# Building blocks three slots earlier in a three-pass graph kernel, with groups of 24 and 30 tiles

### What does this kernel compute?

```python
h = jnp.maximum(_layernorm(x), 0.0)
# layer 0, twice: segment_sum((h @ W)[src] * edge_weight[:, None], dst)
out = _graph_conv(h, W1, src, dst, edge_weight, n)
out = _graph_conv(out, W2, src, dst, edge_weight, n)
x = x + out
h = jnp.maximum(_layernorm(x), 0.0)
S = h[src]
msgs = where(rel == r, relu(relu(S @ W[r].T + b[r]) @ W[r].T + b[r]), msgs)   # r = 0, 1
agg = segment_sum(msgs, dst)
i, f, g, o = split(agg @ W_ih.T + b_ih + b_hh, 4)
c = sigmoid(i) * tanh(g);  hn = sigmoid(o) * tanh(c)
x = x + (relu(relu(hn @ W1.T + b1) @ W2.T + b2) @ W3.T + b3)
```

### What does the change do?

The five clears of the first block's place are issued by ScalarE before the choice of the path. The wait for the weights, and the bias spreading, turning and joining of weights, which stood together in slot 0, are spread over slots 0, 1 and 2. Building of the first pass begins at slot -2 and the first product at slot 6. The small groups have 24 tiles and windows of 216 columns, the large ones 30 tiles; the third pass gathers 83 quads, and the chunk work of the slot that is gone stands in `last_chunks`.

```diff
-PASS_QUADS = (59, 59, 84)
+PASS_QUADS = (59, 59, 83)
-SMALL, LARGE = 25, 28
+SMALL, LARGE = 24, 30
-GROUP_WINDOW = (224, 224, 224, 224, 256, 256)
+GROUP_WINDOW = (216, 216, 216, 216, 256, 256)
...
-BUILDS = (Building(0, 1, 8, 0, None, 0), Building(0, 9, 9, 1, None, 1), Building(0, 18, 9, 2, None, 0),
-          Building(0, 27, 9, 3, None, 1), Building(0, 36, 9, 4, None, 0), Building(0, 45, 8, 5, None, 1),
+BUILDS = (Building(0, -2, 8, 0, None, 0), Building(0, 6, 9, 1, None, 1), Building(0, 15, 9, 2, None, 0),
+          Building(0, 24, 9, 3, None, 1), Building(0, 33, 9, 4, None, 0), Building(0, 42, 9, 5, None, 1),
           Building(2, -4, 9, 4, 0, 1), Building(2, 5, 12, 5, 0, 0), Building(2, 23, 15, 4, 1, 1),
...
-CLEARS = ((0, 0, 1), (0, 4, 5), (0, 15, 4), (0, 24, 4), (0, 33, 4), (0, 42, 4), (1, 43, 5), (1, 51, 5), (2, 21, 2),
+CLEARS = (None, (0, 3, 3), (0, 12, 4), (0, 21, 4), (0, 30, 4), (0, 39, 4), (1, 43, 5), (1, 51, 5), (2, 21, 2),
...
-PRODUCTS = (Product(0, 9, 9, 0, 0), Product(0, 18, 9, 1, 1), Product(0, 27, 9, 0, 2), Product(0, 36, 9, 1, 3),
-            Product(0, 45, 8, 0, 4), Product(0, 53, 6, 1, 5),
+PRODUCTS = (Product(0, 6, 9, 0, 0), Product(0, 15, 9, 1, 1), Product(0, 24, 9, 0, 2), Product(0, 33, 9, 1, 3),
+            Product(0, 42, 9, 0, 4), Product(0, 51, 7, 1, 5),
...
-STARTS[0].update({20: 15, 28: 16, 40: 17, 44: 18, 48: 19, 56: 20, 57: 21, 59: 22, 60: 23, 61: 24, 62: 14})
+STARTS[0].update({16: 15, 24: 16, 36: 17, 40: 18, 44: 19, 52: 20, 56: 21, 59: 22, 60: 23, 61: 24, 62: 14})
...
+WEIGHT_SLOTS = (0, 1, 2)
...   SyncE: when the first kept block is stored
-                    if n in (1, 3, 6, 9):
-                        keep_part((1, 3, 6, 9).index(n))
+                    if n in (0, 3, 6, 9):
+                        keep_part((0, 3, 6, 9).index(n))
...   VectorE, last chunks of the third pass
+                    result(a - 1, ORDER[2][a - 1])
                     cell_state(a, c)
...   VectorE, first pass
                         build_block(0, 0)
+                        split_sources()
+                        for j in range(AHEAD):
+                            operands(j)
+                        for q in range(-BEFORE, 0):
+                            build_steps(0, q)
...
-                        if p == 0 and q == 0:
-                            split_sources()
-                            for j in range(AHEAD):
-                                operands(j)
...   ScalarE, ahead of the choice of the path
+            for piece in range(PIECES):
+                clear_piece(BUILDS[0].place, piece)
...
-            act.wait_ge(weights_in, 16 * WEIGHTS)
             with act.If(disordered == 0):
...
-                        if p == 0 and q == 0:
-                            spread_bias()
-                            copy_weights()
+                        if p == 0 and q in WEIGHT_SLOTS:
+                            (spread_bias, copy_turned_weights, copy_joined_weights)[WEIGHT_SLOTS.index(q)]()
...   TensorE, last chunks of the third pass
-                    gate_product(a, c, 2)
+                    gate_product(a, c, 1, ORDER[2][a - 1])
+                    mlp_third(a - 1, ORDER[2][a - 1])
+                    gate_product(a, c, 2, ORDER[2][a - 1])
                     complete(2, d)
...   TensorE, products
                         if m == 0:
+                            if n == 0:
+                                pe.wait_ge(group_hidden, GROUPS)
+                                pe.wait_ge(group_scaled, sum(SHARES))
...   TensorE, slots
                         multiply_quad(p, q)
-                        if p == 0 and q == 0:
-                            pe.wait_ge(weights_in, 16 * WEIGHTS)
-                            pe.wait_ge(group_hidden, GROUPS)
-                            pe.wait_ge(group_scaled, sum(SHARES))
-                            spread_bias()
-                            join_weights()
+                        if p == 0 and q in WEIGHT_SLOTS:
+                            (spread_bias, turn_weights, join_weights)[WEIGHT_SLOTS.index(q)]()
```

More of the change, by code:

```diff
@@ L364, in unit_column @@
         def unit_column(p, u):
-            return u if unit_rows(p, u) == P else UNITS
+            return UNITS if p < 2 and unit_rows(p, u) < P else u
         def landed(p, q):
@@ L747, in _ @@
             w = GROUP_WINDOW
-            limits = ((PASS_QUADS[2] * QUAD - BLOCK, (BOTH[2] + 1) * P - WIDE, ALU.is_gt),
+            limits = (((PASS_UNITS[2] - 1) * BLOCK, (BOTH[2] + 1) * P - WIDE, ALU.is_gt),
                       (t[0], 14 * P, ALU.is_lt), (t[0], (BOTH[0] + 1) * P - 1, ALU.is_gt),
@@ L1120, in _ @@
                 gate_bias()
+                dve.wait_ge(group_cleared, PIECES)
                 for w in range(CHUNKS):
@@ L1172, in _, with clear_piece @@
             act.wait_ge(const_made, 3)
+            def clear_piece(place, piece):
+                nc.scalar.activation(parts[place][:, piece * PIECE:(piece + 1) * PIECE, :],
+                                     zeros[:].rearrange("p k n -> p (k n)").unsqueeze(1)
+                                     .to_broadcast([P, PIECE, WINDOW]), ACT.Copy).then_inc(group_cleared, 1)
+            for piece in range(PIECES):
+                clear_piece(BUILDS[0].place, piece)
             def copy_unit(p, u, q):
@@ L1187, in clear_part @@
             def clear_part(p, q):
-                for u, (own, first, slots) in enumerate(CLEARS):
+                for u, (own, first, slots) in enumerate(CLEARS[1:], 1):
                     for piece in share(first, slots, q, PIECES) if own == p else ():
@@ L1196, in clear_part @@
                                 act.wait_ge(part_stored[KEPT.index(v)], 16)
-                        nc.scalar.activation(parts[place][:, piece * PIECE:(piece + 1) * PIECE, :],
-                                             zeros[:].rearrange("p k n -> p (k n)").unsqueeze(1)
-                                             .to_broadcast([P, PIECE, WINDOW]), ACT.Copy).then_inc(group_cleared, 1)
+                        clear_piece(place, piece)
             def spread_bias():
+                act.wait_ge(weights_in, 16 * WEIGHTS)
                 act.wait_ge(rel_bias_spread, 1)
@@ L1205, in spread_bias, with copy_turned_weights @@
                 nc.scalar.activation(b3_all[:, :], ps_b[0][:, 0:D], ACT.Copy).then_inc(rel_bias_ready, 1)
-            def copy_weights():
+            def copy_turned_weights():
                 act.wait_ge(weights_turned, 1)
@@ L1211, in copy_weights, with copy_joined_weights @@
                     .then_inc(weights_copied, 1)
+            def copy_joined_weights():
                 act.wait_ge(weights_joined, 1)
@@ L1341, in last_chunks @@
                     c, d = ORDER[2][a], ORDER[2][b]
+                    gate(a, c, 0)
                     gate(a, c, 1)
@@ L1387, in _ @@
                         spread_bias()
-                        copy_weights()
+                        copy_turned_weights()
+                        copy_joined_weights()
                     for c in range(CHUNKS):
@@ L1446, in spread_bias @@
             def spread_bias():
+                pe.wait_ge(weights_in, 16 * WEIGHTS)
                 nc.tensor.matmul(ps_c[0][:, :], ones[0:1, :], b_rel_r[0:1, :], start=True, stop=True)
@@ L1449, in spread_bias, with turn_weights @@
                     .then_inc(rel_bias_spread, 1)
-            def join_weights():
+            def turn_weights():
                 pe.wait_ge(rel_bias_ready, 1)
@@ L1458, in join_weights @@
                 last.then_inc(weights_turned, 1)
+            def join_weights():
                 pe.wait_ge(weights_copied, 1)
@@ L1739, in _ @@
                         spread_bias()
+                        turn_weights()
                         join_weights()
```

### What did one profiled run look like?

How to read it: one execution, slowest core, us unless ns; L and a number is a source line. 1 busy time by engine, 2 the same in 40 slices (tenths; PEclk the granted TensorE clock), 3 DMA queues, 4 the chain that set the end, 5 groups by cost and what they waited for, 6 DMA issues and landing times.

```text
span 1129.7 us, 15991 instructions
## 1 busy us (share of the span) xinstructions
PE 933.8 (83%) x5426; PEld 692.5 (61%) x5426; DVE 503.1 (45%) x1608; ACT 266.7 (24%) x601; POOL 788.2 (70%) x826
## 2 busy tenths in 40 slices
PE   0477998998997999999999787797888489867767
PEld 0236776776775677888888563465566267645435
DVE  7394676667622222323233449553355345212221
ACT  4220312212001022333334640021213011111223
POOL 3777777777743777777776717777777777777771
PEclk9998999999998999999999998899899789998888
DMA  8536556464325655675643426333333733333431
GB/s 270 175 111 209 158 169 214 116 216 119 112 85 182 179 150 156 188 231 170 185 126 117 136 71 209 106 103 112 113 103 112 220 104 113 113 115 103 122 114 45
DMA packets 96924, 162.46 MB, mean 144 GB/s; under 512 B 15495, under 2 KB 70470, under 8 KB 96711
## 3 DMA queue, kind: packets, MB, share of 16 engines
q0 software_dynamic: 38784, 105.96, 32.2%
q1 hardware_dynamic: 58055, 55.42, 15.5%
HBM read 133.77 MB, written 27.55 MB: 143 GB/s over the span
## 4 chain that ended last, share of the span: by engine, by line
PE 72%; DVE 12%; issue 9%; ACT 3%; DVEq 1%; DMA 1%; SPq 1%; ACTq 0%
PE dense_ps L1681 29%; PE build_ps L1650 11%; PE quad_ps L1428 8%; PE window_ps L1441 3%; DVE part L1030 3%; PE ps_a L1488 2%; DVE keyed L1019 2%; PE ps_a L1538 2%; PE ps_c L1522 2%; PE ps_c L1538 2%; PE ps_b L1538 2%; PE ps_a L1522 2%; PE ps_c L1511 2%; PE ps_b L1511 2%; PE ps_a L1548 1%
## 5 line engine op out<-in xcount | busy, mean ns | idle before, releaser
L648 POOL DMA_INDIRECT rows<-table_messages,msg_idx x336 | 326.8, 973 | 124.4 <-issue 100.8
L648 POOL DMA_INDIRECT rows<-table_mid,src_idx x236 | 225.0, 954 | 99.7 <-issue 69.8
L648 POOL DMA_INDIRECT rows<-table_hidden,src_idx x236 | 227.0, 962 | 86.6 <-issue 85.1
L1681 PE MATMUL dense_ps<-part,front 128*128 128x256 f32 (+1 forms) x1000 | 234.0, 381 | 7.9 <-issue 7.9
L1030 DVE TENSOR_TENSOR part<-build_ps,part 128x300 f32 x268 | 124.7, 465 | 212.6 <-PE build_ps L1650 192.5
L1681 PEld LDWEIGHTS dense_ps<-part,front 128*128 128x128 f32 x1000 | 191.4, 196 | 38.4 <-issue 19.3
L1428 PE MATMUL quad_ps<-rows,sel 128*32 128x256 f32 x1616 | 134.8, 403 | 95.3 <-issue 57.7
L1650 PE MATMUL build_ps<-keyed,lo_hot 128*128 128x300 f32 x536 | 187.5, 453 | 14.8 <-DVE part L1030 12.3
L892 DVE TENSOR_TENSOR acc<-window_ps,acc 128x192 f32 x102 | 35.9, 352 | 329.4 <-PE window_ps L1441 329.1
L1650 PEld LDWEIGHTS build_ps<-keyed,lo_hot 128*128 128x128 f32 x536 | 95.4, 197 | 72.8 <-issue 35.5
L1179 ACT ACTIVATE spread_rows<-quad_ps 128x256 f32<-128x256 f32 x102 | 39.1, 383 | 399.7 <-PE quad_ps L1428 379.9
(11 more groups left out here) (213 smaller groups left out, 894.9 us busy)
## 6 DMA issues: line engine op xcount, KB each, us to landing
kept_parts<-part SPq DMA_DIRECT2D x4, 2800.0 KB, 14.3
part<-kept_parts SPq DMA_DIRECT2D x20, 560.0 KB, 7.8
front<-table_messages SPq DMA_DIRECT2D x2, 3072.0 KB
table_messages<-out_rows SPq DMA_DIRECT2D x23, 256.0 KB
rows<-table_messages,msg_idx POOLq DMA_INDIRECT x336
rows<-table_hidden,src_idx POOLq DMA_INDIRECT x236
rows<-table_mid,src_idx POOLq DMA_INDIRECT x236
front<-x SPq DMA_DIRECT2D x5, 640.0 KB, 7.9
```

Source lines behind the costliest of these rows:

```text
L648: pool.indirect_dma_start(rows[:, slot, s, :], None, table[p][:, :], bass.IndirectOffsetOnAxis(ap=index, axis=0))\
L1681: last = nc.tensor.matmul(dense_ps[:, k * WINDOW:k * WINDOW + w], table_rows[:, c, k * P:(k + 1) * P], parts[own.place][:, c, 0:w], start= ...
```

### How fast was the old version?

| | |
|---|---|
| time, median of 3 runs | 1132.64 us (1129.28 to 1133.33) |
| profiled execution: time, span | 1131.56 us, 1129.7 us |
| PE (TensorE matmul) busy | 933.8 us (83%) |
| POOL (GpSimd) busy | 788.2 us (70%) |
| DVE (VectorE) busy | 503.1 us (45%) |
| ACT (ScalarE) busy | 266.7 us (24%) |
| gathers: first to last start, pass 1 | 30.4 to 328.7 us |
| gathers, pass 2 | 354.1 to 653.4 us |
| gathers, pass 3 | 675.8 to 1104.6 us |
| dense matmuls (L1681), instructions | 1600 |
| build matmuls (L1650), instructions | 536 |

### What happened to the run time?

Run time went down by 1.4%.

| | before | changed |
|---|---|---|
| time, median of 4 runs each | 1132.99 us (1129.28 to 1135.94) | 1116.83 us (1115.78 to 1118.58) |
| ratio, 95% interval | | 0.9861 (0.9828 to 0.9893) |
| profiled execution: time, span | 1131.56 us, 1129.7 us | 1118.58 us, 1116.8 us |
| PE busy | 933.8 us (83%) | 930.7 us (83%) |
| POOL busy | 788.2 us (70%) | 782.6 us (70%) |

The account below looks back on a forecast made before the run. TensorE's backlog, not the gathers, was taken to end the first pass. Gains of 12 (first pass), 2.5 (second) and 1 us (third) sum to 15.5, taken as 14: 1118.5 us, range 1111 to 1127.

Parts of the forecast that it names:

- The gathers run at a fixed rate and TensorE is behind them at the pass's end: First pass: 236 gathers at 5.05 us a slot of four; TensorE's last multiply comes about 18 us after the last gather.
- TensorE reaches slot 10 at the old time with three slots more of work done, 10.3 us: First pass opening: 17 dense matmuls at 0.378 us and 8 builds at 0.5 us done earlier, 10.3 us.
- slots near 10 still wait for their gathers: First pass opening: TensorE waits near slot 10 for gathers, 4.22 us at 88.53, so it should arrive at the old time.
- the tempting rival: Early-start-alone test: TensorE's 12 us stand was the gain; second pass's gathers about 343 us, time about 1121; no chance given.
- Narrower windows give 2.7 us in the first pass: Windows of 216 columns for 224 take 5.4 us off 400 dense matmuls, half in each of the first two passes.
- The second pass gains 2.5 us: Second pass: narrower windows shorten it by 2.5 us, as TensorE is busy in over 95% of it.
- The slot less in the third pass gives 1 us: Third pass: one slot less, but TensorE waits for slot 82's gather, 3.07 us at 1099.30; counted as 1 us.
- The way to no gain: Kept-block stores delay gathers, the 4.22 us wait recurs at three later stores, third pass opens slower; time stays 1132 us.
- a discount of 1.5 us: Whole kernel: the terms sum to 15.5 us but 14 is taken, since a smaller backlog covers less.

### Why the forecast held, and where it was off

The main cause of the measured gain is that block building and products of the first pass were placed three slots earlier, into an opening in which TensorE had little to do (busy for 44.0 of the 72 us from 28 to 100). With only the early tables (and the early start, but the old group sizes) the kernel took 1121.7 us against 1132.3 before on the same chip, 10.6 us less; the changed kernel lay 16.2 and 15.6 us under the kernel before in its two measurements. The first pass ends when TensorE has finished its backlog, not when its gathers end: last gathers at 328.7 and 328.3 us, last multiply at 348.49 and 336.44 us.

Step by step:

- *The gathers run at a fixed rate and TensorE is behind them at the pass's end.* Right for this change: the gathers did not move, and the wait for `table_mid` behind them fell from 24.5 to 12.8 us. GpSimd's rows are 0.946 us each and come every 1.27 us on average (298.3 us for 235 steps), but when the data arrive is not in them. The Trainium skill, "Perfetto Trace Analysis", section "DMA Instruction — SWDGE (GPSIMD)", says that such a row ends when descriptors have been written, not when the data has moved. This trace agrees: TensorE waited 5.45 us at 72.03 us for a quad while GpSimd's rows went on, 12 of them between 66 and 80 us.
- *TensorE reaches slot 10 at the old time with three slots more of work done, 10.3 us.* Right in its numbers. These are slot 10's multiplies, the kernel before first:

```profile
92.75 1.08 PE L1428 MATMUL quad_ps<-rows,sel 128*32 128x256 f32 x8 [6.07 <-issue]
```

```profile
92.44 0.64 PE L1444 MATMUL quad_ps<-rows,sel 128*32 128x256 f32 x8
```

  From 28 us to 92.7 and 92.4 us TensorE was busy for 36.8 us before and 47.2 us in the changed kernel, 10.4 us more (11.9 us more in a second profile, up to its slot 10 at 91.29 us). With the early clearing and the spread weights alone, building left in its old slots, 45.72 us of TensorE's work lay between 28 and 100 us (44.02 before, 54.27 in the changed kernel), and the kernel took 1133.3 us, no gain. That also settles the tempting rival, that the 12 us between 38.9 and 51.0 us, in which TensorE had stood for the clearing and the weights, were themselves what was won: they were removed and nothing came of it.
- *The reason given for it: slots near 10 still wait for their gathers.* This did not hold. Slot 10 waited for nothing (second row above). The wait had moved to slot 7: it ended at 77.48 us, 9.7 us after the store of the first kept block was issued, where before it ended at 92.75 us, 9.6 us after that store. Between 77.5 and 92.5 us TensorE worked without a pause (15.00 us of 15.00), and three slots took it 15.0 us, as long as three slots of gathers (15.2 us). That it met the old time at slot 10 was in part luck.
- *Not said in the forecast: without the early start the early tables give less.* With the clearing and the weights put back to their old times under the new tables and sizes the kernel took 1121.1 us, 11.2 us under the kernel before on the same chip, and the second pass's gathers began at 347.6 us instead of 342.0. So the tables pay without the early start, but the early start pays nothing without them.
- *Narrower windows give 2.7 us in the first pass.* Mis-sized: windows of 224 columns put back into the changed kernel moved the second pass's gathers from 342.3 to 343.7 us, 1.4 us. The 0.378 us for each matmul was right (six now take 2.19 us instead of 2.27), so only half of what was saved reached the end of the pass; where the rest went was not traced.
- *The second pass gains 2.5 us, as TensorE is busy over 95% of it.* This step failed. The pass took 321.7 us before and 322.6 us after. In four profiles of kernels with windows of 224 columns it took 321.7 to 323.5 us, in four with 216 it took 322.0 to 325.2 us; the two that differ in nothing but the windows took 323.5 (224) and 322.4 us (216), 1.1 us at most. The 95% holds for the middle of the pass alone; over the whole pass it was 92% (296.28 us of 322). The products stop about 56 us before the pass ends, and from there TensorE has room. Two stretches of the kernel before, around and behind its last product:

```profile
600.00:620.00 20.00, 18.82 (x129) 15.71 (x128) 5.10 (x15) 9.53 (x22) 12.80 (x14) 1.00 0.37 106
620.00:640.00 20.00, 16.48 (x128) 12.61 (x128) 8.83 (x30) 10.29 (x27) 15.13 (x17) 1.00 0.47 139
```

  TensorE's busy time (first number behind the stretch) falls from 18.8 to 16.5 us of 20. The last product was added 265.2 us after the pass's first gather before and 264.4 us after, in these rows, the kernel before first:

```profile
619.25 0.62 DVE L1048 TENSOR_TENSOR acc<-dense_ps,acc 128x448 f32 x1
```

```profile
606.37 0.61 DVE L1052 TENSOR_TENSOR acc<-dense_ps,acc 128x432 f32 x1
```

  The 0.8 us that was left of the saving there was gone by the last gather, 299.3 us before and 299.7 us after the first one. More of the saving was lost ahead of that, in one product that ran at a lower mean granted clock and took 1.1 us longer than before (last section).
- *The slot less in the third pass gives 1 us.* Not resolved: 453.9 us became 452.2, but over all runs 84 quads took 450.9 to 453.9 us in three profiles and 83 quads 449.6 to 453.7 us in five. With the new sizes alone the kernel took 1131.6 us, ratio 0.9994 (0.9973 to 1.0015).
- *The way to no gain: stores of kept blocks delay gathers that the smaller backlog no longer hides.* The wait exists, 5.45 us instead of 4.22 us in the opening, and then it did not come back: from 100 to 330 us, where the three later stores lie, the longest wait of TensorE's weight loads for something that no engine of the profile shows, as a gather's landing is, was 0.8 us, in the changed kernel as here (us in total, times, longest):

```profile
PEld quad_ps L1444 <- issue: 9.5, 23, 0.8
```

  That a store stands behind the opening's wait is read from the overlap (2700 KB, 12.3 us to landing, the hardware queue with 67.7% of the DMA engines' time and the gathers' queue with 23.0%), from the wait's moving with the store by 15.3 us, and from what the gathers' queue carried between 65 and 80 us. The first row is of the changed kernel; the second is of the kernel with the clearing and weights put back, which issues the same store only at 79.44 us (packets, MB, share of 16 engines):

```profile
q0 software_dynamic: 447, 1.22, 23.3%
```

```profile
q0 software_dynamic: 575, 1.57, 37.3%
```

  Both had issued 13 gathers there. Beside the store 1.22 MB moved in place of 1.57. No run left the store out. The Trainium skill, "DMA: Bandwidth & Descriptors", section "Queues, rings and completion order", says that each DMA engine takes turns between its queues a packet at a time; shared engines in this stretch fit that, but do not prove it.
- *Small slips in the sums.* 17 times 0.378 and 8 times 0.5 are 10.4 us, not 10.3. A slot of four gathers is 5.08 us and not 5.05, as 236 starts have 235 steps. The last multiply began 19.8 us after the last gather's start, not 18. None of them moves the forecast by more than a few tenths.

The forecast of 1118.5 us lies 1.7 us above the measured 1116.83, within the scatter of single runs. Two of its terms were wrong or unresolved, one was half its size, and a discount of 1.5 us stood against them, so the closeness of the total is better than its parts and in part luck.

What stays open: with the old sizes under the early tables the kernel took 1121.7 us, with groups of 24 and 30 tiles and windows of 224 columns 1118.7 us, measured on different chips (before 1132.3 and 1133.3), and the second pass's gathers began at 345.1 and 343.7 us. The sizes alone gave nothing, so these 3 to 4 us are either scatter or something that the split into 24 and 30 tiles gives only under the early tables; no run told them apart.

### What carries over to other kernels?

Find the moment at which the bounding engine last catches up with its supplier, and ask what makes it wait there: here the wait moved with a store. Stands removed before that moment gave nothing here, and work moved to before it gave nearly its whole duration (with the old sizes 10.9 us more work by 100 us, and the next pass's first gather 9.0 us earlier). A start that is made earlier pays only with work placed into it, so price the two together. Take an engine's share of busy time from the last stretch before the handover, not from the middle of the pass.

### What did the runs show of the hardware?

A small saving could be seen in the step and not in the time. In the second pass a product of 50 matmuls with 216 columns in place of 224 took 47.5, 45.3 and 46.2 us from add to add in three steps (48.2, 45.9 and 46.9 before), but in the step ahead of them 50.1 us instead of 49.0. In that step the mean granted clock was 0.92 over 22 us, mostly the upper level of 2.4 GHz with some time at 1.2, against 1.00 before; here the same stretch behind the pass's first gather, in the kernel before (430 to 452 us) and the changed one (418 to 440 us):

```profile
430.00:452.00 22.00, 19.57 (x133) 16.07 (x134) 5.97 (x20) 6.82 (x19) 16.52 (x19) 1.00 0.59 169
```

```profile
418.00:440.00 22.00, 19.62 (x127) 15.69 (x126) 5.97 (x20) 5.96 (x17) 16.52 (x19) 0.92 0.58 167
```

TensorE stood in this step for VectorE's selections in both, 2.2 us before and 2.4 us in the changed kernel, so the stand alone does not set them apart. Over the whole step all four profiles with 216 columns show a mean granted clock of 0.97 and 50.1 to 50.4 us, and all four with 224 columns 1.00 and 49.0 to 49.4 us. Three of the four with 216 columns also show 0.92 in the 21 us behind the last product, and none with 224 does (1.00). So in this step the narrower products went with a lower clock and a longer step, whether TensorE stood for 2.2 us or for 2.8. Why the clock was lower with 216 columns no run shows.
